# A four-tile sweep over the products at the end of the last chunk, with half of the projection inside it

## What was changed

The sweep bank by bank now spans the last four steps (12 to 15) in place of two. Since four steps' moving blocks must be there at once, those of steps 12 and 13 are written to places of `t_parts` whose stationary blocks were used up earlier in the visit, and steps 14 and 15 use `s_ring` as steps 10 and 11 leave it; so their conversions and subtractions no longer wait for the steps two before them. On ScalarE and VectorE the conversions and subtractions of steps 14 and 15 stand ahead of the work on tiles 6 and 7 of the chunk before. TensorE does the degree sums and the projection of tiles 0 to 3 between P7 and P4, and that of tiles 4 to 7 after P4, with C22 first and C21 second. VectorE completes C21 only after it has scaled tiles 0 to 3. In the tail GpSimd normalises tiles 0 to 3 and VectorE tiles 4 to 7; the last tile's store is issued by ScalarE's queue.

```diff
+    SWEEP = 4
...
-    LAST_HALVES = 6, 11
-    LAST_DONE = {P1: 3, P2: 4, P6: 6, P5: 8, P3: 10, P7: 12, P4: 14}
+    LAST_FIRST_HALF, LAST_C22, LAST_C21 = 6, 10, 11
+    LAST_DONE = {P1: 2 * SWEEP - 1, P2: 2 * SWEEP, P6: 3 * SWEEP, P5: 4 * SWEEP, P3: 5 * SWEEP, P7: 6 * SWEEP,
+                 P4: 7 * SWEEP}
...
+        def swept(v, t):
+            return isinstance(v, int) and v == VISITS - 1 and t >= STEPS - SWEEP
+        def late(v, t):
+            return swept(v, t) and t < STEPS - RING
+        def late_places(t):
+            first = (t - (STEPS - SWEEP)) * 2
+            return first, first + 2
+        def moving(v, t):
+            if late(v, t):
+                first, end = late_places(t)
+                return t_parts[:, first:end].rearrange("p s b d -> p (s b d)").rearrange("p (b c) -> p b c", c=H)
+            return s_ring[:, t % RING]
+        def moving_freed(v, t, count):
+            if late(v, t):
+                return products(v, (late_places(t)[1] - 1 - 2 * v) % STEPS, PRODUCTS)
+            return products(v, t - (SWEEP if swept(v, t) else RING), count)
...
         def _(pool):
...
-            for m in range(TILES - 1):
+            for m in range(TILES // 2):
...
         def _(sp):
...
-            for m in range(TILES):
-                if m < TILES - 1:
+            for m in range(TILES - 1):
+                if m < TILES // 2:
                     sp.wait_ge(last_normalised, m + 1)
                 else:
-                    sp.wait_ge(last_tile_normalised, 1)
+                    sp.wait_ge(last_tile_normalised, m + 1 - TILES // 2)
...
+            def project_first_half():
+                sum_degrees(LAST)
+                pe.wait_ge(copied, VISITS * COPIES - 2)
+                pe.wait_ge(last_sums, LAST_FIRST_HALF)
+                for m in range(TILES // 2):
+                    project(m, m)
+            def project_second_half():
+                for m in range(TILES // 2, TILES):
+                    if m == TILES // 2:
+                        pe.wait_ge(last_sums, LAST_C22)
+                    if m == BANK7:
+                        pe.wait_ge(rdeg_ready, CHUNKS)
+                    col = m % (TILES // 2) * P
+                    nc.tensor.matmul(acc[m][:, 0:D], c_sb[:, C22, col:col + P], u_sb[:, 0], start=True, stop=False)
+                    if m == TILES // 2:
+                        pe.wait_ge(last_sums, LAST_C21)
+                    nc.tensor.matmul(acc[m][:, 0:D], c_sb[:, C21, col:col + P], u_sb[:, 1],
+                                     start=False, stop=True).then_inc(projected, 1)
...
         def _(pe):
             def visit(v, sweep=0):
...
+                for banks in ((P1, P2), (P6,), (P5,), (P3,), (P7,), (P4,)):
+                    steps += [(t, b) for t in range(STEPS - sweep, STEPS) for b in banks]
                 for t, b in steps:
-                    ring = t % RING
+                    if sweep and t == STEPS - sweep and b == P4:
+                        project_first_half()
...
-            visit(VISITS - 1, sweep=RING)
-            pe.wait_ge(rectified, LAST * TILES)
-            sum_degrees(LAST)
-            pe.wait_ge(copied, VISITS * COPIES - 2)
-            for m in range(TILES):
-                if m == 0:
-                    pe.wait_ge(last_sums, LAST_HALVES[0])
-                if m == TILES // 2:
-                    pe.wait_ge(last_sums, LAST_HALVES[1])
-                if m == BANK7:
-                    pe.wait_ge(rdeg_ready, CHUNKS)
-                project(m, m)
+            visit(VISITS - 1, sweep=SWEEP)
+            project_second_half()
...
         def _(act):
...
-                nc.scalar.activation(s_ring[:, ring, A11:A12 + 1, :], edges[:, slot, 1:6:4, :],
+                    act.wait_ge(multiplied, moving_freed(v, t, 2))
+                nc.scalar.activation(moving(v, t)[:, A11:A12 + 1, :], edges[:, slot, 1:6:4, :],
...
+            def finish_last_visit():
+                v, c = VISITS - 1, LAST - 1
+                convert_plain(v, STEPS - 2)
+                convert_plain(v, STEPS - 1)
+                convert_sum(v, STEPS - 2)
+                convert_sum(v, STEPS - 1)
+                act.wait_ge(projected, LAST * TILES)
+                done = products(v, STEPS - SWEEP, 0)
+                copy_product(v, 0, done + LAST_DONE[P1])
+                find_std(c, TILES - 2)
+                find_std(c, TILES - 1)
+                widen_degrees(LAST)
+                copy_product(v, 1, done + LAST_DONE[P5])
...
-            visit(VISITS - 1, c_done=LAST - 1, c_free=(projected, (LAST - 1) * TILES))
-            act.wait_ge(projected, LAST * TILES)
-            for which in range(2):
-                copy_product(VISITS - 1, which, products(VISITS - 1, STEPS - RING, LAST_DONE[COPIED[which]]))
-            widen_degrees(LAST)
+            visit(VISITS - 1, c_done=LAST - 1, c_free=(projected, (LAST - 1) * TILES), last=True)
+            finish_last_visit()
...
+            act.wait_ge(last_tile_normalised, TILES // 2)
+            act.dma_start(out_tiles[LAST * TILES + tile_of(TILES - 1)], rows_last[:, TILES - 1]).then_inc(
+                last_tile_stored, 16)
...
         def _(dve):
             def combine_last():
...
+                normalise(LAST - 1, TILES - 2)
+                normalise(LAST - 1, TILES - 1)
...
+                nc.vector.tensor_tensor(c_last[:, C22], c_last[:, C22], p_copies[:, 0],
+                                        ALU.add).then_inc(last_sums, 1)
...
-                nc.vector.tensor_tensor(c_last[:, C22], c_last[:, C22], p_copies[:, 0],
-                                        ALU.add).then_inc(last_sums, 1)
-                dve.wait_ge(last_sums, 7)
+                dve.wait_ge(last_sums, 8)
                 nc.vector.tensor_tensor(c_last[:, C21], c_last[:, C21], c_sb[:, C21],
                                         ALU.add).then_inc(last_sums, 1)
-                dve.wait_ge(last_sums, 8)
                 nc.vector.tensor_tensor(c_sb[:, C22], c_sb[:, C21], c_last[:, C22], ALU.add).then_inc(last_sums, 1)
-                dve.wait_ge(multiplied, done + LAST_DONE[P4])
+            def complete_c21():
+                dve.wait_ge(multiplied, products(VISITS - 1, STEPS - SWEEP, LAST_DONE[P4]))
...
+            def finish_last_visit():
+                v, c = VISITS - 1, LAST - 1
+                add_edges(v, STEPS - 2)
+                subtract_edges(v, STEPS - 2)
+                subtract_edges(v, STEPS - 1)
+                count_edges(v, LAST, STEPS - 2)
+                count_edges(v, LAST, STEPS - 1)
+                scale_and_add_x(c, TILES - 2)
+                scale_and_add_x(c, TILES - 1)
...
             for m in range(TILES + 1):
+                if m == TILES // 2:
+                    complete_c21()
                 if m < TILES:
                     scale_and_add_x_last(m)
                 if m and m % 2 == 0:
                     invert_std_last(m // 2 - 1)
-            normalise_last(TILES - 1)
+                if m >= TILES - 1:
+                    normalise_last(2 * m - 2 * TILES + 6)
+                    normalise_last(2 * m - 2 * TILES + 7)
```

More of the change, by code:

```diff
@@ L233, in build_graph_norm @@
         last_stored = sem("last_stored")
+        last_tile_stored = sem("last_tile_stored")
         block = ctx.enter_context(nc.Block())
@@ L389, in _ @@
                 sp.wait_ge(stored[k], 16 * LAST * TILES // OUTS)
-            sp.wait_ge(last_stored, 16 * TILES)
+            sp.wait_ge(last_stored, 16 * (TILES - 1))
+            sp.wait_ge(last_tile_stored, 16)
         @block.tensor
@@ L399, in sum_degrees @@
             def sum_degrees(c):
+                if c:
+                    pe.wait_ge(rectified, c * TILES)
                 pe.wait_ge(deg_widened, c + 1)
@@ L442, in visit @@
                 steps = [(t, b) for t in range(STEPS - sweep) for b in range(PRODUCTS)]
-                for swept in ((P1, P2), (P6,), (P5,), (P3,), (P7,), (P4,)):
-                    steps += [(t, b) for t in range(STEPS - sweep, STEPS) for b in swept]
+                for banks in ((P1, P2), (P6,), (P5,), (P3,), (P7,), (P4,)):
+                    steps += [(t, b) for t in range(STEPS - sweep, STEPS) for b in banks]
                 for t, b in steps:
-                    ring = t % RING
+                    if sweep and t == STEPS - sweep and b == P4:
+                        project_first_half()
                     for s, f in FACTORS[b:b + 1]:
@@ L471, in visit @@
                             done = nc.tensor.matmul(acc[b][:, :], t_parts[:, place_of(v, t), part * PRODUCTS + f, :],
-                                                    s_ring[:, ring, s, :], start=(t == 0 and part == 0),
+                                                    moving(v, t)[:, s, :], start=(t == 0 and part == 0),
                                                     stop=(t == STEPS - 1 and part == 1),
@@ L477, in visit @@
                         if t == 3:
-                            if c_done:
```

(44 more changed lines are left out.)

## What the kernel has to compute

```python
a = adj.astype(float32)
deg = sum(a, axis=0)
agg = einsum('ji,jd->id', a, x) / deg[:, None]
y = x + relu(einsum('id,kd->ik', agg, U))
out = (y - mean(y)) / sqrt(var(y) + 1e-5)      # over each row
```

## The kernel as it stood

| | |
|---|---|
| time, median of 3 runs | 904.15 us (903.9 to 904.55) |
| the profiled execution: its time / its span | 904.32 us / 902.5 us |
| busy: TensorE matmul, VectorE, ScalarE, GpSimd | 889.8 (99%), 807.4 (89%), 657.4 (73%), 211.3 us (23%) |
| one ScalarE conversion (two blocks) / one VectorE subtraction (three blocks) | 1.05 us / 1.75 us |
| one VectorE combination of 128x512 in the last chunk | 0.68 us |
| rectify / squares / scale and add of one last tile | 0.37 / 0.50 / 0.48 us |
| granted TensorE clock, mean | 0.996 of full speed |

### Profiler output for the unedited kernel

One profiled execution on the slowest core, in us unless ns is written; L12 is line 12 of the kernel. 1 busy time (PEld: TensorE's weight loads), 2 busy tenths in 40 slices (PEclk: granted clock), 3 DMA queues, 4 the chain that ended last, 5 costly groups with the idle time before them and its releaser, 6 DMA issues. The chain is left out here.

```text
span 902.5 us, 12820 instructions
## 1 busy us (share of the span) xinstructions
PE 889.8 (99%) x3968; PEld 732.6 (81%) x3968; DVE 807.4 (89%) x1174; ACT 657.4 (73%) x889; POOL 211.3 (23%) x296
## 2 busy tenths in 40 slices
PE   8999999999999999999999999999999999999995
PEld 7888888888888888888888888888888888888884
DVE  4879999898989899898989999999999999999886
ACT  6887667676767666776667787777877777778674
POOL 6312212131222222131223113121121221311302
PEclk9999999999999999999999999999999999999998
DMA  9999989899897979899897999999989999899961
GB/s 140 175 152 164 126 116 121 111 107 110 116 121 110 121 108 121 102 114 114 115 121 92 129 171 95 146 138 126 150 122 137 143 121 148 131 129 147 96 178 53
DMA packets 100001, 113.67 MB, mean 126 GB/s; under 512 B 6832, under 2 KB 95664, under 8 KB 98800
## 3 DMA queue, kind: packets, MB, share of 16 engines
q0 software_dynamic: 73584, 81.02, 86.4%
q1 hardware_dynamic: 26368, 31.99, 11.4%
HBM read 297.53 MB, written 16.78 MB: 348 GB/s over the span
## 5 line engine op out<-in xcount | busy, mean ns | idle before, releaser
L471 PE MATMUL acc<-s_ring,t_parts 128*128 128x512 f32 x3360 | 789.3, 394 | 0.3 <-ACT s_ring L551 0.2
L471 PEld LDWEIGHTS acc<-s_ring,t_parts 128*128 128x128 f32 x3360 | 629.5, 188 | 136.3 <-DVE s_ring L755 4.1
L755 DVE TENSOR_TENSOR s_ring<-edges 128x1536 fp32r<-128x1536 uint8 x240 | 421.1, 1754 | 53.0 <-PE acc L471 43.0
L559 ACT ACTIVATE s_ring<-edges 128x1024 fp32r<-128x1024 uint8 x240 | 253.6, 1057 | 169.1 <-DVE edges L749 100.6
L271 POOL DMA_DIRECT2D edges<-adj x255 | 185.0, 747 | 587.5 <-DVE deg_bytes L764 435.0
L551 ACT ACTIVATE s_ring<-edges 128x1024 fp32r<-128x1024 uint8 x256 | 268.0, 1047 | 9.9 <-DMA edges<-adj 6.2
L764 DVE TENSOR_TENSOR deg_bytes<-deg_bytes,edges 128x512 uint16 (+1 forms) x256 | 107.4, 419 | 2.3
L749 DVE TENSOR_TENSOR edges<-edges 128x1024 uint16<-128x1024 uint16 x128 | 87.6, 685 | 2.4 <-DMA edges<-adj 1.6
L600 ACT ACTIVATE x_raw<-rows,neg_mean 128x256 f32<-128x256 f32 x56 | 28.6, 510 | 46.0 <-DVE neg_mean L851 45.8
L430 PE MATMUL acc<-s_ring,t_parts 128*128 128x512 f32 x192 | 49.3, 391 | 1.7 <-ACT s_ring L551 1.7
L430 PEld LDWEIGHTS acc<-s_ring,t_parts 128*128 128x128 f32 x192 | 35.8, 188 | 9.7 <-ACT s_ring L551 2.5
(11 more groups left out here) (78 smaller groups left out, 327.9 us busy)
## 6 DMA issues: line engine op xcount, KB each, us to landing
edges<-adj POOLq DMA_DIRECT2D x255, 256.0 KB, 11.3
c_first<-c_sb SPq DMA_DIRECT2D x8, 1024.0 KB, 3.8
x_raw<-x SPq DMA_DIRECT2D x14, 512.0 KB, 10.6
x_raw<-x SPq DMA_DIRECT2D x56, 128.0 KB, 7.2
c_sb<-c_first POOLq DMA_DIRECT2D x14, 512.0 KB, 7.3
out<-rows SPq DMA_DIRECT2D x56, 128.0 KB, 5.9
x_raw<-x POOLq DMA_DIRECT2D x5, 512.0 KB, 14.7
c_sb<-x POOLq DMA_DIRECT2D x4, 512.0 KB, 16.7
```

The costliest lines, as they stand in the source:

```text
L471: done = nc.tensor.matmul(acc[b][:, :], t_parts[:, place_of(v, t), part * PRODUCTS + f, :], s_ring[:, ring, s, :], start=(t == 0 and part ...
L559: nc.scalar.activation(s_ring[:, ring, S1:A22 + 1, :], edges[:, slot, 2:5:2, :], ACT.Copy).then_inc(converted, 1)
L755: nc.vector.tensor_tensor(s_ring[:, ring, S3:S4 + 1, :], edges[:, slot, 1:4, :], edges[:, slot, 0:3, :], ALU.subtract).then_inc(subtracted, 1)
```

## Expected

TensorE bounds the kernel up to the last chunk's products and projection, then a chain from rectify to normalisation sets the end. The last store, 898.3 for 898.6, gains 0.3 us: likeliest 903.8 us, range 902.4 to 905.0.

## On the chip

Run time stayed within half a per cent, down by 0.29%.

| | before | after |
|---|---|---|
| median time, 8 runs each | 905.11 us (903.9 to 905.82) | 902.26 us (901.41 to 902.88) |
| span of the profiled execution | 902.5 us | 899.9 us |

The ratio of the times is 0.9971 (95% interval 0.9962 to 0.9981): faster by 0.29%. The sweep spans four steps of the sum over source rows, not four tiles as the title has it, and the change also moves the normalisation of the last chunk's tiles 4 to 6 from GpSimd to VectorE.

What follows compares the result with a forecast made beforehand.

Steps and rivals of the forecast that it cites:

- The time behind the last store: End of the kernel: last store goes at about 898.3 instead of 898.6, 0.3 us gained; no change after it was forecast.
- A new wait for step 15's first conversion: TensorE before step 15: conversion there at about 875.1, matmuls end at 874.85; new 0.3 us wait cancels the old one.
- The first half of the projection: After P7 ends at 883.9: VectorE ready at about 884.1, half the projection runs 884.2 to 887.7, starting 1.5 us sooner.
- P4: Products on TensorE after the projection's first half: end at 889.7.
- C21: VectorE's combination, completed only at 890.9 because VectorE waits in order for the first square root.
- the second half: Rest of the projection on TensorE: ends at about 894.0, 1.2 us later than before (892.83).
- ScalarE's tail: Behind the projection, about one microsecond a tile: fewer squares left, last square root ends at 897.1, against 897.15 before.
- VectorE's normalisation: In the tail, VectorE normalises tiles 6 and 7 until 898.2; before, GpSimd ended at 898.15.
- The last store's own queue: At the end, last store goes at about 898.3 from its own queue, against 898.6 before: 0.3 us gained.
- VectorE reaching the combinations of products 2 us late: Strongest way to the other side: projection's first half waits, P4 and all behind it move, to 905.8 us; slower 0.06.

## Review

### Why the prediction was wrong in size and right in direction

The main cause: GpSimd's closing drain (the instruction that closes each engine's work at the end of the block) set the end of the kernel before, and the change took it off the path by ending GpSimd's work early. In every trace of this study that drain ended 4.1 us after GpSimd's last operation. With tile 6 normalised on GpSimd until 898.15 us it ended at 902.3, while all stores had landed by 900.5. With GpSimd on tiles 0 to 3 alone it ended at 898.8, and the stores, at 899.5, set the end. The new division of the normalisation alone (GpSimd tiles 0 to 3, VectorE tiles 4 to 7), without sweep, split projection or second store queue, took the span from 902.5 to 900.4 us (time ratio 0.9978); the whole change without the division only to 901.9 us (0.9991); and the whole change plus one GpSimd operation that nothing waits for went back to 902.2 us.

The prediction was a gain of 0.3 us, with a chance of 0.80 for a change within 0.2% and 0.14 for a larger gain; measured was 2.6 us in span and a ratio of 0.9971, faster by 0.29%. The measured 902.26 us lies just under the predicted range of 902.4 to 905.0 us, and the 0.3 us were taken from a time of 904.15 us for the kernel before, which over eight runs came out at 905.11 us. The direction was right in good part by luck: 1.7 of the 2.6 us came by a path that the prediction did not have. Point by point:

- **The time behind the last store (the step that failed).** The sum compared only when the last store goes out (898.3 for 898.6) and took the rest, 3.9 us before, to be the same. It measured 2.2 us after. The 1.7 us between are the drain: SyncE's wait for the other engines at the end was 1.9 us before and 0.2 us after. The sign was in the trace before: its chain of waits ended on GpSimd's queue, not on a store. The new division, which made most of the gain, had no price of its own in the sum; it entered only through the moment of the last store. The Trainium skill, Runtime: NRT & Kernel Launch, section "The ~15µs preamble/postamble breakdown", has a closing barrier that waits until all engines are done; this case agrees in that the last engine to arrive decided, though here it is the barrier at the end of the kernel's own block. The Trainium skill, VectorE: DVE Perf Modes, section "The DRAIN you can't avoid", puts the drains of preamble and postamble at about 12 ns on all engines. Those are the drains around the kernel; at the end of this kernel's block SyncE's drain measured 7 ns, but GpSimd's reached 4.1 us beyond its last operation, and for this one the measurement decides.
- **A new wait for step 15's first conversion, put at 0.3 us.** It measured 0.54 us, and for another reason. That conversion was ready at 874.91, ahead of the moment when TensorE was through with the first products of step 14 (875.37). But the code makes TensorE wait for a count of all conversions (`2 * t + 1`, the 31st of the visit), and ScalarE's new order puts the first pair of step 15 in place 30; the 31st is the second pair of step 14, which ended at about 875.8, just before TensorE went on at 875.91. The change reordered the producer under a counting semaphore and left the consumer's number as it was. This is read from the code and the trace; no run tried another count, so what it is worth at the end stays open.
- **The first half of the projection from 884.2 to 887.7, P4 until 889.7, C21 at 890.9, the second half until 894.0.** Measured 884.42, 888.11, 889.96, 890.77 and 894.11. With the 0.26 us taken off by which the changed kernel's trace already began step 12 later, these were right within 0.15 us, but for C21, which came 0.4 us sooner than forecast. It was also right that ScalarE would end no later although TensorE ends 1.28 us later. The later second half is not free, though: ScalarE stood 1.63 us until tile 4 was projected (891.56), and that wait lies on the chain that ended last.
- **ScalarE's tail, last square root at 897.1.** It ended at 896.65. This mis-sized term and its followers (VectorE's normalisation until 897.62, not 898.2; last store at 897.66, not 898.3) are 0.6 us of the miss. Why it was too long stays open, as the prediction gives only about one microsecond a tile for it. In the trace squares can start 0.27 us after the start of the rectify before them, as instructions overlap; charging the full 0.37 us for each of four tiles would make 0.4 us.
- **The last store's own queue, counted as a gain.** Taken alone on the kernel before it left the span at 902.5 us: the stores landed 0.4 us sooner, under the drain. It can pay only once the drain is off the path.
- **VectorE reaching the combinations of products 2 us late, the named danger.** It did not happen: the projection's first half followed the degree sums without a wait.

Sum: 1.7 us from the drain, 0.9 us from the earlier last store. Sweep, split projection and the new order of ScalarE's and VectorE's instructions together bring the last results about 0.7 us sooner: with all of the change but the division GpSimd ended at 897.48 in place of 898.15 us, and the store queue does not touch that time (898.16 with the queue alone). How this splits between sweep and split projection was not tried. The division alone already had the stores down 0.5 us sooner than before (900.0 for 900.5).

### What to carry to other kernels

Read the end of a trace from the closing instructions of every engine, not from the last store alone: here the last engine to be done ended the kernel. Where GpSimd works in the tail, read how long its drain runs beyond its last operation (4.1 us in these traces) and compare with when the stores land; if the drain is later, try that work on an engine whose drain ends with its work, as VectorE's did here. When the order of a producer's instructions is changed, recount each semaphore value that its consumers wait for.

### What the runs showed of the hardware

- GpSimd's closing drain ended 4.1 us after its last operation in all seven traces: the kernel before, the same with the new division alone and with the new store queue alone, the changed one, the changed one with the old division, with a late 128x256 operation of 0.83 us, and with a late 128x1 memset of 0.10 us. What it does in that time the traces do not show.
- The closing drain of VectorE, 0.78 us from 896.9 in the changed kernel, ended with its last operation (897.62) within 0.1 us; SyncE's took 7 ns. In the kernel before, TensorE's drain ended at 892.9 and ScalarE's at 897.2, within 0.1 us of their last work (892.83 and 897.15).
- Matmuls of 128x512 whose two operands both lie in `t_parts` ran as fast as those whose moving block is in `s_ring` (1.07 us for four of either kind in the changed kernel's sweep).
